# Mamba scan kernel: where in the 32 steps of an item the next item's preparation is issued

**Profiler page.** The page is one execution under the profiler, slowest core; times in us unless marked ns, Lnnn a source line. Parts: engine busy times, 40 slices in busy tenths (PEclk is TensorE's granted clock), DMA queues, the critical chain, the costliest instruction groups (busy, mean ns, idle before and its releaser), DMA issues. The chain is left out here.

```text
span 2278.5 us, 32662 instructions
## 1 busy us (share of the span) xinstructions
PE 1891.6 (83%) x10276; PEld 1005.2 (44%) x10276; DVE 1796.8 (79%) x2181; ACT 1385.9 (61%) x2606; POOL 1295.4 (57%) x954
## 2 busy tenths in 40 slices
PE   5798979898989887887986799965688888888886
PEld 5233333333333333344563588852244544444432
DVE  6499999999999999977779899968656665665683
ACT  2666766666667665565354777731476666765666
POOL 5599999989999999912234355545611111111266
PEclk7899999999999998899988799965799999999998
DMA  3254445444545454520030000012422343223112
GB/s 77 92 157 148 157 149 153 153 147 156 153 150 160 147 151 148 167 89 30 1 89 1 1 0 0 0 55 74 120 80 75 98 118 83 86 79 107 55 35 75
DMA packets 156261, 217.53 MB, mean 95 GB/s; under 512 B 31706, under 2 KB 68586, under 8 KB 155498
## 3 DMA queue, kind: packets, MB, share of 16 engines
q1 hardware_dynamic: 152026, 207.41, 29.9%
q0 software_dynamic: 4096, 8.40, 1.4%
HBM read 196.59 MB, written 23.86 MB: 97 GB/s over the span
## 5 line engine op out<-in xcount | busy, mean ns | idle before, releaser
L982 POOL TENSOR_TENSOR m_dBx<-m_du,m_rowB 128x1024 f32<-128x1024 f32 x256 | 603.9, 2386 | 12.3 <-DMA m_rowB<-bc_rows 9.3
L732 PE MATMUL ps<-m_hC,ident 128*128 128x512 f32 x1024 | 513.7, 648 | 103.2 <-DVE m_hC L1064 103.2
L3141 DVE TENSOR_REDUCE a_mx<-ps 128x2 f32<-128x1024 f32 (+2 forms) x320 | 350.8, 1117 | 142.5 <-PE ps L2703 107.0
L2931 ACT ACTIVATE a_pT<-ps 128x512 f32<-128x512 f32 (+2 forms) x640 | 318.5, 559 | 223.0 <-PE ps L2726 196.9
L889 ACT ACTIVATE ps<-m_delta,m_A 128x512 f32<-128x512 f32 x512 | 332.4, 681 | 142.1 <-DVE m_hC L1064 121.8
L732 PEld LDWEIGHTS ps<-m_hC,ident 128*128 128x128 f32 x1024 | 205.7, 208 | 395.3 <-issue 237.5
L3302 POOL TENSOR_SCALAR_AFFINE_SELECT a_pT<-a_pT 128x512 f32<-128x512 f32 x104 | 66.1, 635 | 429.4 <-ACT a_pT L2931 429.1
L1064 DVE TENSOR_TENSOR m_hC<-ps,m_rowC 128x1024 f32<-128x1024 f32 x176 | 215.4, 1224 | 16.4 <-issue 0.9
L1055 DVE TENSOR_TENSOR_SCAN ps<-ps,m_dBx 128x1024 f32<-128x1024 f32 x88 | 201.2, 2286 | 31.7 <-ACT ps L889 29.5
L992 POOL TENSOR_TENSOR m_hC<-m_h,m_rowC 128x1024 f32<-128x1024 f32 x80 | 195.2, 2440 | 43.6 <-DVE m_h L1055 43.5
L1055 DVE TENSOR_TENSOR_SCAN ps<-ps,m_carry,m_dBx 128x1024 f32<-128x1024 f32 x88 | 206.4, 2345 | 10.2 <-ACT m_dBx L914 10.2
(11 more groups left out here) (406 smaller groups left out, 3600.7 us busy)
## 6 DMA issues: line engine op xcount, KB each, us to landing
m_rowB<-bc_rows SPq DMA_DIRECT2D x256, 256.0 KB, 4.0
m_rowC<-bc_rows SPq DMA_DIRECT2D x256, 256.0 KB, 3.4
a_w<-in_L3f_w1T SPq DMA_DIRECT2D x39, 256.0 KB, 2.8
a_w<-in_L3f_w2T SPq DMA_DIRECT2D x39, 256.0 KB, 3.8
expert_rows<-in_zero_rows SPq DMA_DIRECT2D x39, 128.0 KB, 2.6
a_xs<-expert_rows SPq DMA_DIRECT2D x39, 128.0 KB, 2.9
expert_out<-a_y SPq DMA_DIRECT2D x39, 128.0 KB, 3.6
qk_parts<-a_part SPq DMA_DIRECT2D x18, 256.0 KB
```

What stands on the lines that cost most here:

```text
L732: mm = pe.matmul(ps[:, bankY + c, :], k.ident[:], hC[:, n % NBUF, c, :], start=False, stop=n % NS == NS - 1)
L982: pool.tensor_tensor(dBx[:, n % NBUF], du[:, i % 2, :, chunk(i, x)], rowB[:, n % 4, :].unsqueeze(1).to_broadcast([P, HALF, CH]), ALU.mult) ...
L2931: act.activation(dst, src, ACT.Exp).then_inc(t_read, 1)
L3141: dve.tensor_reduce(mx[:, c % 2, :, es[0]:es[0] + len(es), t, x // CH], src, AX_X, ALU.max)\
```

**Starting point.**

- median of three runs: 2285.38 us
- the profiled execution: its own time, its span: 2280.3 us, 2278.5 us
- the Mamba stage, from the first scan to the last: 92.7 to 978.3 us: 885.6 us
- busy in that stretch: VectorE: 831.3 us
- GpSimd: 824.9 us
- TensorE (granted clock 0.93 of full speed): 748.3 us
- ScalarE: 567.8 us

**Reference program.**

```python
xs, z = jnp.split(jnp.einsum('bld,ed->ble', x, inW), 2, axis=-1)
xs = silu(conv1d(xs, convW, kernel=4, causal) + convb)
dt, Bm, Cm = jnp.split(jnp.einsum('bld,ed->ble', xs, xprojW), [8, 24], axis=-1)
dt = softplus(jnp.einsum('blr,dr->bld', dt, dtW) + dtb)
dA, dBx = exp(dt[..., None] * A), dt[..., None] * Bm[:, :, None, :] * xs[..., None]
h = h * dA_t + dBx_t                 # for each t, 256 channels x 16 states
y = einsum('bds,bs->bd', h, C_t)
y = (y + xs * Dskip) * silu(z)
out = jnp.einsum('bld,ed->ble', y, outW)   # both directions, then proj_W and the residual
```

**Change tried.** All in the Mamba stage: the steps at which each engine issues its pieces of the preparation and of the output; ScalarE's step-size activations are issued two a step over four steps instead of four a step at two. The work itself is the same. What is not in the diff stays, the store of the low-rank rows among it, which SyncE issues at step 21 (`if n % STEPS0 == 21: store(i + 1)`, which waits for `xdb1`), after the B and C rows of that step.

```diff
@@ -768,21 +768,20 @@
                     q = n % STEPS0
                     if s == 0:
                         skip(i, x)
-                    if q == 2 and i > 0:
-                        project(i - 1, 1)
-                    if q == 22:
+                    if q in (1, 2) and i > 0:
+                        project(i - 1, q - 1)
+                    if q == 22 and i + 1 == N:
                         project(i, 0)
                     if i + 1 < N:
-                        if q in (3, 5, 8, 9):
-                            conv(i + 1, (3, 5, 8, 9).index(q) // 2, (3, 5, 8, 9).index(q) % 2)
-                        if q == 13:
+                        if q in (4, 6, 9, 12):
+                            conv(i + 1, (4, 6, 9, 12).index(q) // 2, (4, 6, 9, 12).index(q) % 2)
+                        if q == 17:
                             low(i + 1, 0)
                             low(i + 1, 1)
-                        if q in (15, 19):
-                            for t in range(NT_S):
-                                step_size(i + 1, (q - 15) // 4, t)
-                        if q in (24, 25, 29, 30):
-                            gate(i + 1, (q - 24) // 5, (q - 24) % 5)
+                        if 19 <= q <= 22:
+                            step_size(i + 1, (q - 19) // 2, (q - 19) % 2)
+                        if q in (24, 25, 28, 29):
+                            gate(i + 1, (q - 24) // 4, q % 4)
                     if s not in POOL_STATES:
                         add_up(n)
                     if s - 1 in POOL_STATES:
@@ -817,21 +816,20 @@
                             act.wait_ge(s_store, 16 * i)
                         A_PREP.done(act.copy(xdb[:, t * CH:t * CH + CH], ps[0:2 * NS + RANK, bankP + 1 - t, :]), f"xdb{t}", i)
 
-                def step_parts(i, c):
+                def step_parts(i, c, t):
 
                     d = ITEMS[i][0]
-                    for t in range(NT_S):
-                        cols = slice(t * CH, t * CH + CH)
-                        act.wait_ge(PE_PREP.sem, PE_PREP.at(f"dt{c}{t}", i))
-                        if c == 0 and t == 0 and i >= 1:
-                            act.wait_ge(V_PREP.sem, V_PREP.at("delta1", i - 1))
-                        if c == 0 and t == 0 and i >= 2:
-                            act.wait_ge(decayed, step(i - 1, 0, 0) * HALF)
-                            act.wait_ge(G_PREP.sem, G_PREP.at("reset1", i - 2))
-                        A_PREP.done(act.activation(delta[:, i % 2, c, cols], ps[:, bankP + 1 - t, :], ACT.Relu,
-                                                   bias=col[:, d, 1, c:c + 1]), f"relu{c}{t}", i)
-                        A_PREP.done(act.activation(soft[:, c, cols], ps[:, bankP + 1 - t, :], ACT.Abs,
-                                                   bias=col[:, d, 1, c:c + 1]), f"abs{c}{t}", i)
+                    cols = slice(t * CH, t * CH + CH)
+                    act.wait_ge(PE_PREP.sem, PE_PREP.at(f"dt{c}{t}", i))
+                    if c == 0 and t == 0 and i >= 1:
+                        act.wait_ge(V_PREP.sem, V_PREP.at("delta1", i - 1))
+                    if c == 0 and t == 0 and i >= 2:
+                        act.wait_ge(decayed, step(i - 1, 0, 0) * HALF)
+                        act.wait_ge(G_PREP.sem, G_PREP.at("reset1", i - 2))
+                    A_PREP.done(act.activation(delta[:, i % 2, c, cols], ps[:, bankP + 1 - t, :], ACT.Relu,
+                                               bias=col[:, d, 1, c:c + 1]), f"relu{c}{t}", i)
+                    A_PREP.done(act.activation(soft[:, c, cols], ps[:, bankP + 1 - t, :], ACT.Abs,
+                                               bias=col[:, d, 1, c:c + 1]), f"abs{c}{t}", i)
 
                 def step_exp(i):
 
@@ -917,8 +915,9 @@
                 inputs(0, 0)
                 inputs(0, 1)
                 rows(0)
-                step_parts(0, 0)
-                step_parts(0, 1)
+                for c in range(HALF):
+                    for t in range(NT_S):
+                        step_parts(0, c, t)
                 step_exp(0)
                 step_log(0)
                 gate(0, 0)
@@ -927,28 +926,28 @@
                 for n in range(NST):
                     i, x, s = parts(n)
                     q = n % STEPS0
-                    if q == 0:
-                        second_decay(i)
                     decay(n)
                     join(n)
-                    if q == 6 and i > 0:
-                        residual(i - 1, 1)
-                    if q == 25:
+                    if q in (4, 5) and i > 0:
+                        residual(i - 1, q - 4)
+                    if q == 25 and i + 1 == N:
                         residual(i, 0)
+                    if q == 10:
+                        second_decay(i)
                     if i + 1 < N:
-                        if q in (7, 12):
-                            inputs(i + 1, (q - 7) // 5)
-                        if q == 15:
+                        if q in (8, 16):
+                            inputs(i + 1, (q - 8) // 8)
+                        if q == 20:
                             rows(i + 1)
-                        if q in (18, 22):
-                            step_parts(i + 1, (q - 18) // 4)
-                        if q == 23:
+                        if 21 <= q <= 24:
+                            step_parts(i + 1, (q - 21) // 2, (q - 21) % 2)
+                        if q == 25:
                             step_exp(i + 1)
-                        if q == 24:
+                        if q == 26:
                             step_log(i + 1)
-                        if q == 28:
+                        if q == 27:
                             gate(i + 1, 0)
-                    if q == 1 and i > 0:
+                    if q == 0 and i > 0:
                         gate(i, 1)
                     if n > 0:
                         keep(n - 1)
@@ -1001,7 +1000,7 @@
                     product(n)
                     if n > 1:
                         weigh(n - 2)
-                    if q == 8:
+                    if q == 12:
                         inputs(i, 1)
                     if q == 29 and i + 1 < N:
                         inputs(i + 1, 0)
@@ -1070,8 +1069,10 @@
                     i, x, s = parts(n)
                     q = n % STEPS0
                     scan(n)
-                    if q in (25, 26) and i + 1 < N:
-                        add_soft(i + 1, q - 25)
+                    if q == 8 and i > 0:
+                        add_soft(i, 1)
+                    if q == 27 and i + 1 < N:
+                        add_soft(i + 1, 0)
                     if s not in POOL_STATES:
                         weigh(n)
                     if s == 0 and n > 0:
```

**Forecast.** VectorE was taken as the bound, busy 831.3 of 885.6 us between first and last scan. Terms -29 + 14 = -15 us took 2285.4 us to about 2270 us, range 2252 to 2288.

**After the run.** Run time went up by 0.96%.

The changed kernel took 2310.03 us, the median of ten runs (2303.61 to 2314.04), against 2285.99 us for the kernel before (ten runs, 2278.01 to 2299.47): a ratio of 1.0096, 95% interval 1.0075 to 1.0118. It is slower by 24 us. The profiled execution took 2304.86 us with a span of 2303.0 us.

A forecast was written before the change was run, and what follows sets the result against it.

The forecast's parts named there:

- What bounds the kernel: First to last scan: VectorE bounds, working 831.3 of 885.6 us, GpSimd 824.9; only VectorE's idle time can be gained.
- The cost of the late store: SyncE's store at step 21 waits for ScalarE's step 20: 2 us per item for VectorE, 7 items, +14 us.
- The lateness itself: Step 22: the B row comes 3.4 us later; GpSimd's product ends near 502.4 where the scan began at 501.0.
- this delay: After GpSimd's product of step 22: the weighing queued behind it delays the next product too, within the 2 us per item.
- The prediction's own path to a slower kernel: GpSimd loses 3.4 us and more per item, VectorE stalls 4 to 5 us: 29 gained, 35 lost, about 2291 us.
- 29 us of VectorE's waits would go: VectorE's waits: some 25 of 29.5 us for decays and 4 of 10.2 us for joining the halves go, -29 us.
- VectorE's additions of step sizes were put at nothing: Mamba stage: no term for them; the work of VectorE and GpSimd was said to stay the same.
- steps with VectorE weighing both neighbours: SiLUs and gates stand where VectorE weighs both neighbouring steps, so the decays have the longest time to come.

**Why the prediction was wrong.**

The prediction was 2270 us, from 29 us gained and 14 us lost; the kernel went from 2286.0 to 2310.0 us. The main cause is a store that was not moved with the work that feeds it. ScalarE now makes the next item's low-rank rows (the rows that hold B and C) at step 20 instead of 15. SyncE, whose program has their store at step 21, waits there and issues it 3.7 to 5.0 us after the row before it (0.4 us in the kernel before), with the B rows of the next steps behind it, and GpSimd's products that need those rows come late. With the store two steps later the changed kernel took 2283.9 us, 26 us less and level with the kernel before (ratio 0.999, 0.997 to 1.0011); with a similar, somewhat longer hold put into the kernel before (5.4 to 5.8 us), that kernel rose from 2282.3 to 2312.3 us.

- **What bounds the kernel: right.** VectorE is the bound, and only its idle time was to change. Its scans kept their lengths, and the Mamba stage grew by 26.0 us, by VectorE's idle time (+19.0 us) and its additions of step sizes (+7.0 us).
- **The cost of the late store: the mechanism was right, the term was mis-sized.** It was put at 2 us in each of seven items, 14 us. VectorE idles 29.4 us in steps 22, 23 and 26, where it idled 2.5 us: 27 us, nearly twice as much. The lateness itself was well estimated: the prediction made the B row 3.4 us late; it is issued 4.0 us later on average, and GpSimd's product of step 22 starts 3.4 us later against the scan of step 20 (4.25 us after it, mean of seven items, instead of 0.81). What was mis-sized is what VectorE loses by it. The first wait, before step 22, is 1.2 us an item. GpSimd's next work is then a weighing of 2.4 us, and only after it the next product, so the scan of step 23 waits a further 2.27 us in each item; the prediction named this delay, but its 2 us leave little for it. Step 26 adds 0.7 us. The prediction's own path to a slower kernel had 4 to 5 us an item here, where 3.8 were measured; its time of 2291 us was still too low, because it counted the full gain of 29 us.
- **29 us of VectorE's waits would go: this step failed.** It took 25 us from the waits for ScalarE's decays and 4 us from those for the join. Outside steps 22, 23 and 26 VectorE's idle time fell from 38.7 to 30.8 us, 8 us. Of the 29.5 us of waits for decays, 6.6 us stand before the first scan of the stage, which the change does not touch (6.7 after), so only 22.9 us were there to be gained, and 9.5 went. The waits before step 29, which were waits for the join, went (8.2 us), and those before step 13 fell from 9.9 to 4.4 us. But the largest group, before steps 8 and 9, stayed: 16.2 us before, 18.0 after. The prediction looked at where ScalarE has room and left TensorE out. ScalarE's SiLU waits there for convolutions; the kernel before already showed such waits, 5.1 us, and the change moves a second projection of 2.7 us in front of them, with the convolutions one step later and two additions between them instead of one. That wait is 30.9 us now. With that projection back in its own item alone it was 17.8 us, the idle time before steps 8 and 9 was 9.9 us and the kernel took 2296.6 us; with the store moved too it took 2272.2 us, a ratio of 0.9949 (0.9927 to 0.9971) to the kernel before.
- **VectorE's additions of step sizes were put at nothing: they were taken as the same work.** The 14 of the seven later items took 34.6 us instead of 27.6; at their new steps, 27 and 8 instead of 25 and 26, they meet more of GpSimd's work, as the last section shows.

The three measured terms make the growth of the stage: -8 + 27 + 7 = 26 us.

The idea of the change is to put ScalarE's long pieces where its decays have the longest time to come. The prediction describes these places as steps with VectorE weighing both neighbours. The diff does something else: VectorE weighs the step itself and the one before (SiLUs at 8 and 16, gates at 27 and 0, where they stood at 7, 12, 28 and 1), and the step after each is GpSimd's. This bears out once nothing else is late: with the store and that projection both moved, the idle time outside steps 22, 23 and 26 was 19.0 us instead of 38.7, two thirds of the 29 us. What is left open: the 9 to 11 us of idle time in steps 22 and 23 that stay when the store stands at step 23, of which the trace shows ScalarE waiting for a step-size matmul (2.52 us in one item) ahead of the decays of step 22; and the extra length of the additions. Neither was tried by itself.

**What to carry to other kernels.**

When a piece of work is moved to a later step, follow its result through every queue that takes it in program order: a DMA queue that waits for it stops the loads behind it, and four buffers of rows did not cover a hold of 3.7 to 5.0 us here. For each piece that is moved into a gap of one engine, ask what the engine that makes its input does just then. And take the cost of one late link as the first wait plus the in-order work that now stands between it and the next link.

**What the runs showed of the hardware.**

An addition of two operands in SBUF (128 x 1024, fp32) takes 1.20 us on VectorE when it has its way; beside GpSimd's products it took up to 5.48 us. Timeline of all engines, the changed kernel, step 8 of an item; then the kernel before, step 25:

```profile
460.37 7.00 POOL L981 TENSOR_TENSOR m_dBx<-m_du,m_rowB 128x1024 f32<-128x1024 f32 x3
...
462.97 5.48 DVE L1028 TENSOR_TENSOR m_delta<-m_delta,m_soft 128x1024 f32<-128x1024 f32 x1
```

```profile
513.56 2.74 DVE L1029 TENSOR_TENSOR m_delta<-m_delta,m_soft 128x1024 f32<-128x1024 f32 x1
...
515.15 3.34 POOL L992 TENSOR_TENSOR m_hC<-m_h,m_rowC 128x1024 f32<-128x1024 f32 x1
```

The first one starts while the second of GpSimd's three products is under way and ends 1.08 us after the third is over at 467.37, so it was held over the rest of one product and the whole of the next, not over one instruction. In the second, GpSimd's turn to wait: its weighing takes 3.34 us, not the usual 2.35, while the addition ends. Weighings on VectorE, with one operand in PSUM, stay between 1.20 and 1.23 us whatever GpSimd does (176 of them in either kernel). By the Trainium skill, "SBUF — State Buffer", section "Who interferes with whom", a VectorE instruction with two SBUF inputs contends with a GpSimd instruction that reads SBUF, and one with at most one, outside the modes that use two ports, does not. The trace agrees: up to 5.48 us for the additions, at most 1.23 us for the weighings. So the place of such an addition matters: where it falls into GpSimd's run of products it took up to 4.6 times its 1.20 us; the 7 us by which the 14 additions grew were read from the traces, and no run moved them alone.
